# Expert layers: where the first two blocks of the second dispatch are turned

## Chip, cores, metric

The kernel runs on one core of a Trainium2 chip. The metric is the device time of one execution in microseconds; the profile's span runs from the first to the last instruction of one profiled execution. Names: PE is TensorE, DVE is VectorE, ACT is ScalarE, POOL is GpSimd, SP is SyncE, which here only issues DMAs.

## What is computed

Four residual layers over `x` of shape (2, 1024, 128): causal attention with 16 heads, a mixture of experts, windowed attention with 8 heads, and the same mixture of experts again, each on a layer norm of its input. The change touches the two expert layers:

```python
scores = einsum('bsd,nd->bsn', x, Wr) + br           # 8 experts
w      = softmax(scores)
idx    = top_k(scores + biases, 2)                    # two experts for each token
val    = w[idx] / sum(w[idx])
h      = x @ Wl1[n] + bl1[n]                          # 128 -> 512, halves a and b
y      = (silu(a) * b) @ Wl2[n] + bl2[n]              # 256 -> 128
out    = sum over the two picked experts of val * y
```

## The kernel before, in words

Each expert layer is a stage, `moe(0)` and `moe(1)`. The tokens of a batch are one dispatch, so a stage has two. For a dispatch DVE works out a slot for every pair of token and expert; POOL scatters the normed rows to these slots in DRAM (`expert_rows`, 16 indirect DMAs, L1003), sorted by expert and padded to blocks of 128 rows. There are BLOCKS = 23 blocks to a dispatch and 46 to a stage. SP loads the rows of a dispatch back into `block_rows` with four DMAs of 3, 5, 7 and 8 blocks (`load_blocks`, L902), once all its scatters have landed. It does that at the plan's entry LOAD, which for the second dispatch stands behind step 21 (BLOCKS - 2), and the same queue stores every block's result (L907).

A stage runs in steps from -2 to 47, and all engines walk through the same plan (`moe_plan`), each with an in-order queue. In step n PE does, in this order: the up products of block n (eight, L1953, in two halves), the down product of block n - 2 (L1958, counted as four matmuls), and the turn (transpose) of the rows of block n + 2 (`turn_rows`, L1949). `X_AHEAD = 2` and `DOWN_LAG = 2` are these distances. `turn_rows` waits for the chunk of rows (`s_rows_in`) where a block is the first of its chunk, and for the copy of the block turned before it (`s_bt_c`), because all turns write to the same place of PSUM bank 3. ACT does in step n: silu of block n (L1283), the copy of the turned rows of block n + 2 to `block_t` (`rows_copy_t`, L1260), and the copy of the expert's up weights for block n + 2 (`place_weights`, L1273). DVE gates block n (L1544), adds the bias to the down product of block n - 2 (L1554), and for a second dispatch copies the other half of the weights of block n + 2 (L1565).

So the turn of block 23, the first of the second dispatch, stands at the end of step 21, and the turn of block 24 at the end of step 22; steps 21 and 22 multiply blocks 21 and 22 of the first dispatch. In the second stage the same blocks are numbers 69 and 70 of the whole count.

At step 26 POOL begins to gather the results of the first dispatch (L1013, 16 indirect DMAs), when all of them are stored; DVE adds them to `x_rolled` in steps 34 and 40 (L1454). The results of the second dispatch are gathered after the stage.

Of the kernel before, what the change touches and what calls it, by code (L numbers as in the profile page):

```python
# [171 lines left out]
BLOCKS = (PICKS * TOKENS + EXPERTS * (P - 1)) // P  # L172
BLOCK_ROWS = BLOCKS * P
PAIR_BLOCKS = BATCH * BLOCKS
# [11 lines left out]
DOWN_LAG, X_AHEAD = 2, 2  # L186


def moe_plan(m):

    d, g = 2 * m, (1 + 2 * m) * QUADS
    beside = {2: [("NORMALISE", g + 2)], 3: [("TURN", g + 2), ("NORMALISE", g + 3)],
              4: [("ROUTER", g + 2), ("TURN", g + 3)], 5: [("ROUTER", g + 3)]}
    if m == 0:
        beside.update({-2: [("FINISH", 0)], -1: [("FINISH", 1)], 0: [("FINISH", 2)], 1: [("FINISH", 3), ("NSTATS", g + 2)]})
        beside[2].append(("NSTATS", g + 3))
    else:
        beside[-2] = [("NSTATS", g + 3)]
    for k in range(3):
        beside.setdefault(5 + k, []).append(("ROUTE", d + 1))  # L200
    beside[7].append(("EXP", d + 1))
    beside[8] = [("RANK", d + 1)]
    beside[9] = [("SLOTS", d + 1)]
    beside[10] = [("SLOTS", d + 1), ("SCATTER", d + 1)]
    beside[11] = beside[12] = [("SLOTS", d + 1)]
    beside[BLOCKS + 1] = beside[BLOCKS + 2] = [("WEIGH", d + 1)]
    beside[BLOCKS - 2] = [("LOAD", d + 1)]
    beside[BLOCKS + 3] = [("GATHER", 2 * d), ("GATHER", 2 * d + 1)]
    beside[34], beside[40] = [("COMBINE", 2 * d)], [("COMBINE", 2 * d + 1)]
    if m == 0:  # L210
        beside[4].append(("B_CONST", 0))
        beside[35] = [("NSTATS", 2 * QUADS)]
        beside[41] = [("NORMALISE", 2 * QUADS)]
        beside[42] = [("TURN", 2 * QUADS), ("NSTATS", 2 * QUADS + 1)]
        beside[43] = [("B_QK", 0), ("B_BIAS", 0)]
        beside[44], beside[45] = [("B_K_MASK", 0)], [("B_K_MASK", 1), ("NORMALISE", 2 * QUADS + 1)]
        beside[46] = [("B_V", 0), ("B_BIAS", 1)]
    plan = [("LOAD", d)]
    for step in range(-X_AHEAD, PAIR_BLOCKS + DOWN_LAG):
        plan += [("STEP", step)] + beside.get(step, [])  # L220
    plan += [("GATHER", 2 * d + 2), ("GATHER" if m else "GATHER_SOME", 2 * d + 3)]
    if m == 1:
        plan += [("COMBINE", 2 * d + 2), ("COMBINE", 2 * d + 3)]
    return plan


def block_at(m, step, ahead):

    at = step + ahead
    return PAIR_BLOCKS * m + at if 0 <= at < PAIR_BLOCKS else None  # L230
# [36 lines left out]
POOL_QUADS = (QUADS, QUADS + 1, 3 * QUADS)  # L267
B_PLAN = b_plan()
MOE_PLANS = [moe_plan(m) for m in range(2)]


# [15 lines left out]
def build(nc, x, w_q, w_k, w_v, w_proj, b_proj, select, b_in_wt, b_in_b, b_in_b_t, b_out_wt, b_out_b,  # L287
          wr_t, br, wl1, bl1_t, wl2, bl2, biases, ident, ident_bf, causal, key_rows,
          head_mask, order, before, rank_consts, out):
    with ExitStack() as ctx:  # L290
# [250 lines left out]
        def load_experts(eng, engine_type, d):  # L541

            eng.wait_ge(s_experts, d + 1)
            return nc.values_load_multi_w_load_instructions(packed_s[0:1, d % 2, :], engines=[engine_type], bass_reorder=False)[1]
# [6 lines left out]
        def by_act(k):  # L551

            return k // BLOCKS % 2 == 0
# [547 lines left out]
        def _(act):  # L1101
# [79 lines left out]
            def ctx_finish(k):  # L1181

                act.wait_ge(s_ctxf_t, k + 1)
                if k == 0:
                    act.wait_ge(s_ring1, RING1["PROJECT", 0, 1] + 1)
                nc.scalar.copy(ctx_t[:, k * QCOLS:(k + 1) * QCOLS], ps[:, 6, :]).then_inc(s_ctxf, 1)
                if k == 0:
                    nc.scalar.copy(ctx_t[:, TOKENS:TOKENS + ROLL], ps[:, 6, 0:ROLL]).then_inc(s_ctxf, 1)
# [5 lines left out]
            def dispatch(kind, n):  # L1194
                if kind == "TURN":
                    norm_copy(act, n)
                if kind == "EXP":
                    router_exp(n)
# [43 lines left out]
            def b_q_copy(c):  # L1242
                act.wait_ge(s_bqk, 2 * c + 1)
                if c >= 2:
                    act.wait_ge(s_bs, QT * (c - 1))
                nc.scalar.activation(bq_s[:, c % 2, :], ps[:, b_banks(c)[0], :], ACT.Identity, bias=b_bin[:, 0:1])\
                    .then_inc(s_bq_c, 1)

            def b_k_mask(c, masks):
                act.wait_ge(s_bconst, 1)  # L1250
                act.wait_ge(s_bqk, 2 * c + 2)
                for h in masks:
                    nc.scalar.activation(bk_s[c % 2][:, h, :], ps[:, b_banks(c)[1], :], ACT.Identity,
                                         bias=mask_bias[:, h:h + 1], scale=mask_s[:, h:h + 1]).then_inc(s_bk_c, 1)
# [31 lines left out]
            def moe(m):  # L1286
                for kind, n in MOE_PLANS[m]:
                    if kind == "FINISH" and n < 2:
                        ctx_finish(n)
                    if kind == "STEP":  # L1290
                        for stage, ahead in ((silu, 0), (rows_copy_t, X_AHEAD), (place_weights, X_AHEAD)):
                            k = block_at(m, n, ahead)
                            if k is not None:
                                stage(k)
                    if kind == "B_QK":
                        b_q_copy(n)
                    if kind == "B_K_MASK":
                        b_k_mask(n // 2, range(2 * (n % 2), 2 * (n % 2) + 2))
                    dispatch(kind, n)

            moe(0)

            def b_exp(p):
# [15 lines left out]
            for kind, n in B_PLAN:  # L1319
# [9 lines left out]
                if kind == "O":  # L1329
                    b_ot_copy(n)  # L1330
            moe(1)


# [319 lines left out]
        def _(pe):  # L1653
# [288 lines left out]
            def turn_rows(k):  # L1942
                d, i = divmod(k, BLOCKS)
                for j, (lo, _) in enumerate(CHUNKS):
                    if i == lo:
                        pe.wait_ge(s_rows_in[d % 2][j], 16 * (d // 2 + 1))
                if k:
                    pe.wait_ge(s_bt_c, k)
                nc.tensor.transpose(ps[:, 3, 0:P], block_rows[d % 2][:, i, :], ident_s[:]).then_inc(s_bt, 1)  # L1949

            def up(k, c):
                bank = UP_BANKS[k % 2][c // HALF_TILES]
                return nc.tensor.matmul(ps[:, bank, c % HALF_TILES * P:(c % HALF_TILES + 1) * P],  # L1953
                                        w1_block[:, k % W_BUFS, c * P:(c + 1) * P], x_t[:, k % X_BUFS, :],
                                        start=True, stop=True)

            def down(k, f):
                return nc.tensor.matmul(ps[:, 5, 0:P], hidden[:, k % HIDDEN_BUFS, f, :], flat(of_expert(w2_s, packs, k)[:, :, f, :]),  # L1958
                                        start=f == 0, stop=f == HALF_TILES - 1)

            def block_step(m, step):

                u, d, x = block_at(m, step, 0), block_at(m, step, -DOWN_LAG), block_at(m, step, X_AHEAD)
                if u is not None:
                    pe.wait_ge(s_bt_c, u + 1)
                    pe.wait_ge(s_w1_a, u + 1)
                    if u >= 2:
                        pe.wait_ge(s_silu, HALF_TILES * (u - 1))
                    for c in range(HALF_TILES):
                        ins = up(u, c)  # L1970
                    ins.then_inc(s_up_a, 1)
                    if u >= 2:
                        pe.wait_ge(s_gate, HALF_TILES * (u - 1))
                    if not by_act(u):
                        pe.wait_ge(s_w1_b, u // BLOCKS // 2 * BLOCKS + u % BLOCKS + 1)
                    for c in range(HALF_TILES, UP_TILES):
                        ins = up(u, c)
                    ins.then_inc(s_up_b, 1)
                if d is not None:
                    if d % BLOCKS == 0:  # L1980
                        packs[d // BLOCKS] = load_experts(pe, mybir.EngineType.PE, d // BLOCKS)
                    if d:
                        pe.wait_ge(s_y_c, d)
                    if d == PAIR_BLOCKS:
                        pe.wait_ge(s_badd, QUADS)
                    for f in range(HALF_TILES):
                        pe.wait_ge(s_gate, HALF_TILES * d + f + 1)
                        ins = down(d, f)
                    ins.then_inc(s_down, 1)
                if x is not None:  # L1990
                    turn_rows(x)

            def b_qk(c):
                b, col = quad_cols(c)
# [209 lines left out]
```

## Time and profile before

| what | value |
|---|---|
| median of 3 runs | 626.83 us (626.0 to 628.42) |
| profiled execution | 627.63 us, span 625.7 us |
| PE busy | 475.7 us, 76% of the span |
| DVE busy | 414.1 us, 66% |
| ACT busy | 357.1 us, 57% |
| POOL busy | 230.1 us, 37% |
| mean granted TensorE clock | 0.899 of full speed |

The page gives for each engine its busy time, the chain of work that ended last, and groups of instructions by source line with the idle time before them and what ended it. An arrow `<-` in brackets names what an engine waited for. The first expert stage lies at about 289 to 406 us of the span, the second at about 496 to 597 us, with the windowed attention between them.

### The profile page before, as it was taken

Reading aid. Unit: us, or ns where it says so; the run is one execution under the profiler, and the core shown is the slowest. Engines: PE = TensorE matmul, PEld = TensorE weight load, DVE = VectorE, ACT = ScalarE, POOL = GpSimd, SP = SyncE. Lnnn points to the kernel's source line nnn. Section 1 sums busy time; section 2 is a strip of 40 time slices with the busy share of each in tenths; the row PEclk is TensorE's granted clock in tenths of the full one; section 3 lists DMA queues with packets and bytes.
Section 4 is the critical chain, followed back from the end, with each engine's and each line's share of the span. In section 5 each row is a group of like instructions: output and inputs, shape, how many; then the busy total and the mean of one; then the engine's idle time right before and its main releaser. Section 6 shows DMA issues by size and latency. Waiting matters only on the chain.

```text
span 625.7 us, 12840 instructions
## 1 busy us (share of the span) xinstructions
PE 475.7 (76%) x4083; PEld 298.4 (48%) x4084; DVE 414.1 (66%) x1041; ACT 357.1 (57%) x862; POOL 230.1 (37%) x318
## 2 busy tenths in 40 slices
PE   1678988898898899787788698768657597788800
PEld 0244232333333423224788698646345496688800
DVE  3697888888879689621656378775776466457712
ACT  1457777677767657586467366555332287656500
POOL 2307242321305323741306355264406403627054
PEclk9997999999999969898879799997785799979965
DMA  7460855108260200130002522011001401244212
GB/s 129 105 180 19 166 159 160 53 2 124 33 202 17 55 0 9 38 99 25 14 21 77 144 73 73 28 48 28 0 2 39 127 23 47 87 130 106 61 44 69
DMA packets 60048, 44.06 MB, mean 70 GB/s; under 512 B 7940, under 2 KB 56452, under 8 KB 59972
## 3 DMA queue, kind: packets, MB, share of 16 engines
q1 hardware_dynamic: 55888, 34.85, 22.5%
q0 software_dynamic: 4096, 8.40, 4.7%
q8 instruction: 35, 0.57, 0.4%
q14 instruction: 29, 0.24, 0.1%
HBM read 22.45 MB, written 20.58 MB: 69 GB/s over the span
## 4 chain that ended last, share of the span: by engine, by line
PE 40%; issue 19%; POOL 16%; DVE 10%; ACT 8%; DMA 5%; SPq 1%; DVEq 1%; POOLq 0%; ACTq 0%
PE ps L1786 10%; POOL expert_rows L1003 8%; PE ps L1767 7%; PE ps L1953 6%; ACT probs L1163 5%; POOL block_rows L1013 4%; PE ps L1958 4%; PE ps L1732 4%; DVE tile_max L1396 2%; DVE x_rolled L1454 2%; DMA x_rolled<-in_x 1%; PE ps L1746 1%; DMA block_rows<-expert_rows 1%; DMA expert_rows<-x_normed,slot 1%; PE ps L1949 1%
## 5 line engine op out<-in xcount | busy, mean ns | idle before, releaser
L1396 DVE TENSOR_REDUCE tile_max<-ps 128x2 f32<-128x1024 f32 (+1 forms) x144 | 172.1, 1221 | 31.5 <-PE ps L1746 23.0
L1163 ACT ACTIVATE probs<-ps 128x512 f32<-128x512 f32 (+1 forms) x320 | 154.9, 560 | 64.9 <-PE ps L1767 64.7
L1953 PE MATMUL ps<-block_t,w_of_block 128*128 128x128 f32 x736 | 108.0, 295 | 0.8 <-issue 0.8
L1953 PEld LDWEIGHTS ps<-block_t,w_of_block 128*128 128x128 f32 x736 | 100.0, 211 | 1.7 <-issue 1.6
L1767 PE MATMUL ps<-stacked_k_q 54*128 54x512 bf16 (+3 forms) x384 | 84.1, 342 | 20.1 <-ACT probs L1163 18.3
L1544 DVE SCALAR_TENSOR_TENSOR hidden<-ps,b_of_block,silu 128x128 f32<-128x128 f32 x184 | 56.1, 345 | 62.5 <-ACT silu L1283 38.7
L1003 POOL DMA_INDIRECT expert_rows<-x_normed,slot x64 | 62.9, 982 | 86.9 <-DVE slot L700 44.3
L1013 POOL DMA_INDIRECT block_rows<-expert_results,slot x64 | 61.0, 954 | 70.7 <-DMA expert_results<-y_s 52.3
L1786 PE MATMUL ps<-probs,v_ones 128*9 128x512 f32 (+3 forms) x768 | 80.2, 506 | 5.1 <-ACT ctx_s L1171 3.9
L1958 PE MATMUL ps<-w_s,hidden 128*128 x368 | 65.3, 302 | 22.9 <-DVE y_s L1554 22.2
L987 POOL TENSOR_SCALAR_AFFINE_SELECT probs<-probs 128x512 f32<-128x512 f32 x64 | 39.9, 634 | 111.5 <-ACT probs L1163 111.2
L1732 PE MATMUL ps<-stacked_k_q 51*128 51x512 bf16 (+3 forms) x384 | 70.0, 342 | 11.0 <-DVE tile_max L1396 7.4
L1767 PEld LDWEIGHTS ps<-stacked_k_q 54*128 54x128 bf16 x384 | 23.6, 95 | 104.7 <-ACT probs L1163 82.0
L1958 PEld LDWEIGHTS ps<-w_s,hidden 128*128 128x128 f32 x368 | 51.0, 200 | 30.9 <-issue 28.9
L1260 ACT COPY block_t<-ps 128x128 f32<-128x128 f32 x92 | 24.4, 266 | 69.2 <-PE ps L1949 68.9
L1283 ACT ACTIVATE silu<-ps,b_of_block 128x128 f32<-128x128 f32 x184 | 57.2, 362 | 6.0 <-PE ps L1953 5.8
L1273 ACT COPY w_of_block<-w_s 128x512 f32 (+1 forms) x92 | 47.2, 513 | 3.5 <-PE ps L1953 1.8
L1949 PE MATMUL ps<-ident_s,block_rows 128*128 128x128 f32 x92 | 27.3, 297 | 14.4 <-DMA block_rows<-expert_rows 13.4
L1554 DVE TENSOR_TENSOR y_s<-ps,b_s 128x128 f32<-128x128 f32 x92 | 26.3, 285 | 11.6 <-PE ps L1958 10.3
L1454 DVE SCALAR_TENSOR_TENSOR x_rolled<-block_rows,pick_weight,x_rolled 128x128 f32<-128x128 f32 x64 | 18.8, 347 | 20.9 <-DMA block_rows<-expert_results,slot 20.5
L1732 PEld LDWEIGHTS ps<-stacked_k_q 51*128 51x128 bf16 x384 | 20.2, 97 | 22.2 <-DVE tile_max L1396 12.5
L596 POOL TENSOR_TENSOR rstd<-var_eps,minus_half 128x4 f32<-128x4 f32 x12 | 12.3, 1028 | 49.6 <-DVE var_eps L576 34.4
(162 smaller groups left out, 605.6 us busy)
## 6 DMA issues: line engine op xcount, KB each, us to landing
qk_parts<-scratch SPq DMA_DIRECT2D x48, 128.0 KB, 2.4
expert_results<-y_s SPq DMA_DIRECT2D x92, 64.0 KB
expert_rows<-zeros SPq DMA_DIRECT2D x2, 1472.0 KB, 9.6
stacked_k_q<-qk_parts SPq DMA_DIRECT2D x8, 288.0 KB, 10.2
w_s<-in_wl SPq DMA_DIRECT2D x1, 2048.0 KB, 10.0
block_rows<-expert_rows SPq DMA_DIRECT2D x4, 512.0 KB, 6.4
block_rows<-expert_rows SPq DMA_DIRECT2D x4, 448.0 KB, 5.3
stacked_k_q<-qk_parts SPq DMA_DIRECT2D x16, 96.0 KB, 2.7
```

Source lines behind the costliest of these rows:

```text
L1003: nc.gpsimd.indirect_dma_start(xd[b], bass.IndirectOffsetOnAxis(ap=slot_s[:, b, k, t:t + 1], axis=0), xn[:, b * BTILES + t, :], None).then ...
L1013: nc.gpsimd.indirect_dma_start(block_rows[b][:, k * BTILES + t, :], None, yd[b], bass.IndirectOffsetOnAxis(ap=slot_s[:, b, k, t:t + 1], ax ...
L1163: nc.scalar.activation(probs[:, k % PROBS, h, 0:w], ps[:, ring2_bank(entry), 0:w], ACT.Exp, scale=A_SCALE).then_inc(s_ring2_read, 1)
L1273: nc.scalar.copy(w1_block[:, k % W_BUFS, 0:cols], flat(of_expert(w1_s, packs, k)[:, :, 0:cols])).then_inc(s_w1_a, 1)
L1283: nc.scalar.activation(silu_s[:, k % 2, f, :], ps[:, UP_BANKS[k % 2][0], f * P:(f + 1) * P], ACT.Silu, bias=b1_block[:, d % 2, f, i:i + 1] ...
L1396: nc.vector.tensor_reduce(dst, src, AX.X, ALU.max, negate=True).then_inc(s_ring1_read, 1)
L1544: nc.vector.scalar_tensor_tensor(out=hidden[:, k % HIDDEN_BUFS, f, :], in0=ps[:, UP_BANKS[k % 2][1], f * P:(f + 1) * P], scalar=b1_block[: ...
L1732: ins = nc.tensor.matmul(ps[:, bank + g, at:at + w], q_rows[b][rows, i // QT, pair, i % QT * P:(i % QT + 1) * P], k_rows[b][rows, pair, ke ...
L1767: ins = nc.tensor.matmul(ps[:, ring2_bank(entry), at:at + w], k_rows[b][rows, 2 * hg + l, j * P:(j + 1) * P], q_rows[b][rows, c, 2 * hg + ...
L1786: ins = nc.tensor.matmul(ps[32 * h:32 * h + VCOLS, 6, q:q + w], v_s[:, b * TILES + j, hg * GROUP + h, :], probs[:, k % PROBS, h, at:at + w ...
L1953: return nc.tensor.matmul(ps[:, bank, c % HALF_TILES * P:(c % HALF_TILES + 1) * P], w1_block[:, k % W_BUFS, c * P:(c + 1) * P], x_t[:, k % ...
L1958: return nc.tensor.matmul(ps[:, 5, 0:P], hidden[:, k % HIDDEN_BUFS, f, :], flat(of_expert(w2_s, packs, k)[:, :, f, :]), start=f == 0, stop ...
```

## The change

In step 23 (`BLOCKS`) of each stage PE first turns the rows of blocks 23 and 24, and then goes on with the step as before, whose last entry is the turn of block 25. Steps 21 and 22 turn no rows. ACT's copies of the turned rows follow: the copies of blocks 23 and 24 stand at the start of step 23, ahead of its silu. The copies of the weights for blocks 23 and 24 stay in steps 21 and 22. All other steps are as they were.

```diff
+def rows_at(m, step):
+
+    if step == BLOCKS:
+        return [PAIR_BLOCKS * m + BLOCKS + n for n in range(X_AHEAD)], [block_at(m, step, X_AHEAD)]
+    return [], [] if BLOCKS <= step + X_AHEAD < BLOCKS + X_AHEAD else [block_at(m, step, X_AHEAD)]
@@ ACT, moe(m) @@
-                        for stage, ahead in ((silu, 0), (rows_copy_t, X_AHEAD), (place_weights, X_AHEAD)):
-                            k = block_at(m, n, ahead)
-                            if k is not None:
-                                stage(k)
+                        first, last = rows_at(m, n)
+                        u, x = block_at(m, n, 0), block_at(m, n, X_AHEAD)
+                        for k in first:
+                            rows_copy_t(k)
+                        if u is not None:
+                            silu(u)
+                        if x is not None:
+                            for k in last:
+                                rows_copy_t(k)
+                            place_weights(x)
@@ PE, block_step(m, step) @@
-                u, d, x = block_at(m, step, 0), block_at(m, step, -DOWN_LAG), block_at(m, step, X_AHEAD)
+                u, d = block_at(m, step, 0), block_at(m, step, -DOWN_LAG)
+                first, last = rows_at(m, step)
+                for x in first:
+                    turn_rows(x)
...
-                if x is not None:
-                    turn_rows(x)
+                for x in last:
+                    if x is not None:
+                        turn_rows(x)
```

## Rows read from the trace of the kernel before

**Rows 1.** PE's waits: line <- releaser: us in total, times, longest.
```profile
PE ps L1949 <- DMA block_rows<-expert_rows: 13.4, 3, 5.2
```
**Rows 2.** Timeline, first stage: start, us, engine, line, operation, count, [idle before <- releaser].
```profile
347.49 0.62 ACT L1273 COPY w_of_block<-w_s 128x512 f32 x1
...
348.04 0.71 PE L1958 MATMUL ps<-w_s,hidden 128*128 x4
...
349.04 0.29 DVE L1554 TENSOR_TENSOR y_s<-ps,b_s 128x128 f32<-128x128 f32 x1
349.25 0.96 POOL L1003 DMA_INDIRECT expert_rows<-x_normed,slot  x1 [0.30 <-issue]
350.21 0.29 DVE L1565 COPY w_of_block<-w_s 128x256 f32 x1 [0.87 <-issue]
351.50 2.08 SPq L902 DMA_DIRECT2D block_rows<-expert_rows  x4
...
353.93 0.47 PE L1949 MATMUL ps<-ident_s,block_rows 128*128 128x128 f32 x1 [5.18 <-DMA block_rows<-expert_rows]
...
354.20 1.92 PE L1953 MATMUL ps<-block_t,w_of_block 128*128 128x128 f32 x8
...
356.97 1.91 PE L1953 MATMUL ps<-block_t,w_of_block 128*128 128x128 f32 x8
...
358.68 0.95 PE L1958 MATMUL ps<-w_s,hidden 128*128 x4
...
359.58 1.06 PE L1953 MATMUL ps<-block_t,w_of_block 128*128 128x128 f32 x8
...
360.56 0.71 PE L1958 MATMUL ps<-w_s,hidden 128*128 x4
...
361.21 0.61 PE L1953 MATMUL ps<-block_t,w_of_block 128*128 128x128 f32 x4
```
**Rows 3.** Windows: stretch, length, PE busy (instructions), granted clock, DMA share, GB/s.
```profile
348.70:352.50 3.80, 0.04 (x1) 1.00 0.19 61
352.60:359.30 6.70, 5.37 (x25) 0.50 0.85 234
359.40:363.00 3.60, 3.60 (x30) 1.00 0.12 36
547.20:553.90 6.70, 4.88 (x23) 0.50 0.84 235
492.60:502.60 10.00, 5.70 (x23) 0.50 0.56 157
333.00:334.80 1.80, 0.00 (x0) 1.00 0.21 73
```
**Rows 4.** Timeline of PE around the second stage's step 21.
```profile
543.21 0.71 PE L1958 MATMUL ps<-w_s,hidden 128*128 x4
549.01 0.47 PE L1949 MATMUL ps<-ident_s,block_rows 128*128 128x128 f32 x1 [5.09 <-DMA block_rows<-expert_rows]
...
552.05 1.92 PE L1953 MATMUL ps<-block_t,w_of_block 128*128 128x128 f32 x8
...
556.04 1.06 PE L1953 MATMUL ps<-block_t,w_of_block 128*128 128x128 f32 x8
```
**Rows 5.** Timeline of PE, the first turns of the second stage.
```profile
496.35 0.45 PE L1949 MATMUL ps<-ident_s,block_rows 128*128 128x128 f32 x1 [3.13 <-DMA block_rows<-expert_rows]
497.15 0.48 PE L1949 MATMUL ps<-ident_s,block_rows 128*128 128x128 f32 x1 [0.36 <-ACT block_t L1260]
498.44 2.05 PE L1953 MATMUL ps<-block_t,w_of_block 128*128 128x128 f32 x8 [0.81 <-issue]
```
**Rows 6.** Timeline: the gathers of POOL and the first addition of DVE.
```profile
364.27 0.99 POOL L1013 DMA_INDIRECT block_rows<-expert_results,slot  x1 [14.06 <-DMA expert_results<-y_s]
378.50 2.31 DVE L1454 SCALAR_TENSOR_TENSOR x_rolled<-block_rows,pick_weight,x_rolled 128x128 f32<-128x128 f32 x8
599.04 0.94 POOL L1013 DMA_INDIRECT block_rows<-expert_results,slot  x1 [20.66 <-DMA expert_results<-y_s]
```

## The prediction, made blind

> **What bounds the kernel now.** I read the page first: PE is busy for 76% of the span and heads the chain of waits with 40%, with POOL's indirect transfers second. In both stages of the expert layers the chain runs through PE's products, then through POOL's gathers, which wait for the last stored results. Next I asked who PE waited for. Its wait for `block_rows` from the DMA is 13.4 us in three places, the longest 5.2 us [rows 1]; the timelines put the two long ones into the middle of the two expert stages, and the third (3.1 us) at the start of the second stage, where the change does nothing. The reader is to see in [rows 2] why PE stands: the last product of step 21 (L1958) starts at 348.04; the next entry in PE's queue is the turn of block 23, the first block of the second dispatch, and its rows are still being written. POOL's last scatter starts at 349.25, SP can issue the four loads only at 351.50, and the turn comes at 353.93 after 5.18 us of idle time. Behind it in PE's queue stand step 22's products, which need nothing of that dispatch. The second stage repeats this: turn at 549.01 after 5.09 us [rows 4]. The windows by clock show a second price: at 348.7 to 352.5 the granted clock is 1.00 while PE stands, then it is 0.50 (1.2 GHz) from 352.6 to 359.3, and again from 547.2 to 553.9 [rows 3]. A step that takes 1.63 us at 2.4 GHz (359.58 to 361.21) takes 2.77 us there (354.20 to 356.97) [rows 2].
>
> **The change, part by part.** (1) *Work put under the wait.* Steps 21 and 22 end without a turn, so PE goes on from step 21's product to step 22. Its eight up products need block 22 turned and its weights copied (L1273 begins at 347.49, 0.62 us), so they start near 348.6. Step 22's down product waits for y_s of the block before (349.04 + 0.29 = 349.33) and for gates that are long done: near 349.6, with 0.7 us to run. PE then stands from about 350.3 to 353.93, 3.6 us instead of 5.2. The scatters, the slots and the four loads are not touched: POOL's queue is the same, and SP issues the loads ahead of the store of step 22's result both before and after. So the rows land at the same moment.
>
> (2) *What comes back behind the rows.* Before, PE did at 353.93: turn, up 22, down 20, turn, up 23 at 356.97. Now: turn of 23, ACT's copy, turn of 24 (it waits for that copy, as both use one PSUM bank), up 23. The start of the second stage has just this sequence at the low clock: turn at 496.35, next turn at 497.15, so 0.80 us from one to the other [rows 5]. From a turn to the first up product it is 0.27 us (353.93 to 354.20). Up 23 starts at 353.93 + 0.80 + 0.27 = 355.00, which is 1.97 us earlier. The second stage: 549.01 + 1.07 = 550.08 for 552.05, again 1.97 us. Bounds of the exposed turn and copy: 0.60 us (the same at the full clock, my estimate from a turn of 0.27 instead of 0.47) and 1.3 us (the 1.29 us from the second turn at 497.15 to the first product at 498.44 is the worst delay of this kind here, and came from weights that were copied late); I take 0.80, as that row is this very sequence. The 1.3 would cost 0.5 us at each place.
>
> (3) *What the clock takes back.* The low stretch ended at 359.3 to 359.4 and 553.9, after some 5 us of unbroken products. I take it to end at the same moment, as PE's work begins again at the same moment. Then the 1.97 us won are filled with later products that now run at 1.2 GHz. First stage: up 23 at 355.00, up 24 at 355.00 + 2.77 = 357.77, its down product 1.71 us later (356.97 to 358.68) at 359.48, next up product 0.65 us later (360.56 to 361.21) at 360.13, against 361.21: 1.08 us are left. Second stage: up products at 550.08 and 552.85; at 553.9 they have run 1.05 of 1.71 us, the other 0.66 us shrink by 1.63/2.77 to 0.39; plus 0.65, the next ones start at 554.94 against 556.04 [rows 4]: 1.10 us are left.
>
> (4) *Edits costed at nothing.* ACT and DVE copy the weights of blocks 23 and 24 while PE waits (DVE's copy is already at 350.21, ACT's had been behind the turn's copy); the cover is the 3.6 us of idle PE, and if it were gone ACT's 0.4 us copy would be late once. ACT's two row copies go ahead of step 23's silu, which waits for products that come later anyway. DVE's gate and result of step 22 fall into the wait as well. SP stores that result right behind its four loads, about 4 us earlier: 64 KB more beside some 1.5 MB, while the next chunk of rows is not needed before step 24, near 360. No instruction is added.
>
> (5) *Does it reach the end?* After the first place PE goes nearly unbroken to the end of the stage. POOL's gathers start at 364.27, released by the store of block 22's result, which moves with the products; DVE's first addition of gathered rows (378.50) shows no wait in front of it, and both its step and its gathers move alike. In the second stage the last gathers start at 599.04, released by the last stored result [rows 6]; from there a fixed 26.7 us lead to the end of the span. So the gains add: 1.08 + 1.10 = 2.2 us. The profiled execution took 627.63 us (span 625.7 and 1.9 around it) and would come to 625.4; it lies 0.8 above the median of the runs, 626.83, which goes to 624.6.
>
> The Trainium skill bears on part 3: "TensorE: Matmul & The Clock Gate", Part 1, What's actually happening, says that the return to the full clock is a budget of time and not a number of matmuls. By that rule part 3 holds and the sum stays 2.2 us; were it a number of matmuls, the first rival's 3.9 us would follow. The two low stretches here can't decide it, since they held almost equal work (25 and 23 products and turns [rows 3]).
>
> **The rivals.**
> *The whole lead survives.* If the clock returns after as much work as before, or a little earlier, the 1.97 us stay at both places: 3.9 us, 622.9. For it: PE has less idle time before the rows. Against: the return came after nearly the same time at both places.
> *The clock does not fall at all.* PE now stands 3.6 us. A wait of 1.8 us (333.0 to 334.8) left the clock at 1.00 [rows 3], but it fell after 3.8 us of the wait at 348.7. Then up 23 starts near 353.93 + 0.60 + 0.11 = 354.64, two fast steps bring the next to 357.90 against 361.21: 3.3 us twice, 620.2. That fits only if 3.6 us is just too short, and other short breaks (494 to 496, 3.1 us) lie wholly in a low stretch.
> *Slower.* Right at the return PE now has a gap behind the first turn, where before it had unbroken products. At the start of the second stage such gaps (496.35 to 498.44) went with a low stretch of 10 us (492.6 to 502.6), for 6.8 us at the other two places. If the gap holds the clock down 3.4 us longer, each place loses 3.4 x (1 - 1.63/2.77) = 1.4 us, more than the 1.1 it won: 627.4. It decides from 2.7 us of longer low clock at each place. Against it: the gap here is about 0.4 us of idle engine, there it was 0.36 and 0.81 and three microseconds of idle stood inside the low stretch.
> *Absorbed.* POOL's run of 16 gathers or DVE's additions could set the pace of the stage behind, or the clock in the windowed attention could fall at another place: 626.8. Against it: no wait of DVE in front of 378.50, and both ends hang on stored results.
> That the change does not do what it says (rows landing later because of the earlier store) would show as a turn later than 353.9; I see nothing that moves it.
>
> **How the numbers follow.** Forecast case 50% (its own range 623.8 to 625.4, from the exposed copy's bounds and half a microsecond of clock at each place), whole lead 20%, clock stays up 5%, slower 10%, absorbed 13%, others 2%. Predicted time 624.6 us. Range 622.4 to 626.9: it leaves out the case without a fall of the clock, the worse half of the slower case and the tails. Half a percent, 3.1 us, is about what a measurement of this kernel can tell from no change. Below 623.7 lie three quarters of the whole-lead case, the case of the clock that stays up, and a tail of the forecast: 0.23. Above 630.0 only an accumulation of the slower case: 0.03. Within: 0.74.
>
> **What would show it.** Part 1: step 22's up and down products between 348.6 and 350.4, ahead of the wait for rows, and a wait of about 3.6 us at each place. Part 2: two turns 0.8 us apart and up products 1.1 us behind the rows. Part 3: the low clock ending some 5.4 us behind the rows. Part 5: from the landing of the rows to POOL's first gather 9.2 to 9.3 us instead of 10.34, and 26.7 us from the first gather of the last dispatch to the end. It is wrong if the rows land later, if DVE begins to wait for gathered rows in step 34, or if the low clock lasts a stretch longer or does not come.

## The result, and the profile after

In 20 executions of each kernel, taken in turn, the changed kernel has a median of 627.93 us and a mean of 625.5, the kernel before 628.23 and 627.7. Single executions of the changed kernel lie between 615.8 and 635.8 us, those of the kernel before between 623.8 and 630.5. The ratio is 0.986 (0.983 to 0.989); it compares only the executions within 1.5% of the fastest one of each kernel, and that leaves out the slower half of the changed one's (from 627 us up) and next to none of the other's, so the means are the fairer measure here. In three repeats the ratios were 0.9966 (0.9937 to 0.9995), 0.992 (0.987 to 0.997) and 0.996 (0.992 to 1.000), and the means lay 0.7, 3.1 and 2.1 us below. Weighted over all 48 executions the change wins 2.0 us in the mean, with a standard error of about 0.8.

The profiled execution of the changed kernel took 628.89 us, longer than the one of the kernel before (627.63), at nearly the same mean clock (0.898 for 0.899). So the two traces can't be compared end to end; they have to be compared stretch by stretch. PE's timeline at the first stall, against [rows 2] (start, us, engine, line, operation, count, [idle before <- releaser]):

```profile
348.96 1.06 PE L1966 MATMUL ps<-block_t,w_of_block 128*128 128x128 f32 x8
349.94 0.71 PE L1971 MATMUL ps<-w_s,hidden 128*128 x4
350.48 1.06 PE L1966 MATMUL ps<-block_t,w_of_block 128*128 128x128 f32 x8
351.57 0.71 PE L1971 MATMUL ps<-w_s,hidden 128*128 x4
356.21 0.48 PE L1962 MATMUL ps<-ident_s,block_rows 128*128 128x128 f32 x1 [3.94 <-DMA block_rows<-expert_rows]
357.05 0.47 PE L1962 MATMUL ps<-ident_s,block_rows 128*128 128x128 f32 x1 [0.36 <-ACT block_t L1267]
357.32 1.92 PE L1966 MATMUL ps<-block_t,w_of_block 128*128 128x128 f32 x8
```

The step does what it says. Step 22's products (350.48 and 351.57) run ahead of the wait, which is 3.94 us instead of 5.18. The two turns stand 0.84 us apart, and the up products start 1.11 us behind the first of them. The same at the second stall, against [rows 4]:

```profile
547.75 0.71 PE L1971 MATMUL ps<-w_s,hidden 128*128 x4
551.76 0.33 PE L1962 MATMUL ps<-ident_s,block_rows 128*128 128x128 f32 x1 [3.30 <-DMA block_rows<-expert_rows]
552.44 0.33 PE L1962 MATMUL ps<-ident_s,block_rows 128*128 128x128 f32 x1 [0.36 <-ACT block_t L1267]
552.61 1.08 PE L1966 MATMUL ps<-block_t,w_of_block 128*128 128x128 f32 x8
```

The granted clock in windows, against [rows 3] (stretch, length, PE busy (instructions), granted clock, DMA share, GB/s):

```profile
355.60:362.20 6.60, 5.63 (x25) 0.50 0.78 217
396.60:399.80 3.20, 3.20 (x16) 0.50 0.09 26
547.90:553.40 5.50, 1.84 (x14) 1.00 0.58 174
553.60:556.90 3.30, 3.30 (x18) 0.50 0.88 227
```

Two things are new. At the second stall the clock is still up when the rows land (551.76) and falls for one short stretch only behind it. And there is a low stretch at 396.6, late in the first stage, where PE is busy throughout; the first trace of the kernel before has none there (later traces of it do, e14 and e15 below). POOL's gathers, against [rows 6]:

```profile
365.71 1.00 POOL L1020 DMA_INDIRECT block_rows<-expert_results,slot  x1 [13.42 <-DMA expert_results<-y_s]
411.41 1.02 POOL L1020 DMA_INDIRECT block_rows<-expert_results,slot  x1 [3.79 <-DMA expert_results<-y_s]
559.60 1.00 POOL L1020 DMA_INDIRECT block_rows<-expert_results,slot  x1 [11.70 <-DMA expert_results<-y_s]
600.17 0.94 POOL L1020 DMA_INDIRECT block_rows<-expert_results,slot  x1 [20.67 <-DMA expert_results<-y_s]
```

From the turn of block 23 to the first gather it is 9.50 us now (10.34 before), but from there to the next dispatch's gather 45.70, where the kernel before had 44.06 (364.27 to 408.33). At the second stall it is 7.84 us instead of 9.49, and the way from there to the last gather is the same (40.57 and 40.54).

These stretches can be read in every trace. The table holds them for all traces, in us: (a) when SP issues the second dispatch's load, first stage; (b) from that load to the first gather; (c) from there to the second dispatch's gather; (d) the windowed attention, to the next scatter; (e) to the scatter after it; (f) from the second stage's load to its first gather. From that scatter to the load it is 21.8 to 21.9 us in all of them.

| kernel | a | b | c | b + c | d | e | f |
|---|---|---|---|---|---|---|---|
| before, first trace | 351.50 | 12.77 | 44.06 | 56.83 | 63.66 | 52.53 | 12.11 |
| before (e2) | 350.61 | 12.72 | 44.07 | 56.79 | 63.60 | 52.40 | 12.21 |
| before (e14) | 352.39 | 11.78 | 45.74 | 57.52 | 62.36 | 53.59 | 12.22 |
| before (e15) | 350.34 | 11.85 | 45.74 | 57.59 | 62.56 | 53.95 | 12.03 |
| changed, first trace | 353.59 | 12.12 | 45.70 | 57.82 | 63.67 | 52.36 | 10.31 |
| changed (e1) | 347.74 | 11.59 | 45.71 | 57.30 | 65.28 | 53.80 | 10.95 |
| changed (e9) | 344.10 | 11.55 | 44.05 | 55.60 | 63.79 | 53.56 | 10.48 |
| changed (e10) | 350.69 | 12.06 | 45.71 | 57.77 | 63.46 | 53.10 | 10.57 |
| first stage only (e3) | 350.35 | 12.08 | 45.70 | 57.78 | 65.38 | 53.52 | 12.40 |
| first stage only (e11) | 346.29 | 11.52 | 44.06 | 55.58 | 61.58 | 52.92 | 11.59 |
| second stage only (e4) | 351.97 | 13.06 | 44.08 | 57.14 | 63.75 | 53.23 | 10.35 |
| changed + delay (e5) | 352.43 | 12.03 | 45.89 | 57.92 | 65.41 | 53.65 | 11.04 |
| before + delay (e6) | 351.99 | 11.76 | 49.43 | 61.19 | 63.76 | 52.36 | 12.10 |
| before + 1 product (e13) | 349.50 | 11.81 | 45.92 | 57.73 | 65.44 | 53.00 | 12.46 |
| changed, 22 fillers (e7) | 348.90 | 11.08 | 43.52 | 54.60 | 66.69 | 52.36 | 10.29 |
| before, 34 fillers (e8) | 348.21 | 13.14 | 44.21 | 57.35 | 66.91 | 52.33 | 12.92 |
| e7 + 6 in two steps (e12) | 352.77 | 10.86 | 43.83 | 54.69 | 67.05 | 52.31 | 10.32 |
| the same again (e16) | 350.29 | 11.01 | 43.77 | 54.78 | 65.33 | 53.65 | 10.30 |
| 14 fillers + 6 (e17) | 351.78 | 9.65 | 44.10 | 53.75 | 65.18 | 52.32 | 9.32 |
| 14 fillers (e18) | 351.06 | 9.49 | 44.26 | 53.75 | 65.16 | 52.11 | 9.75 |

### The profile page after: what moved, and what is told of

Its sections match the earlier page's. It is cut to its first block, busy times and chain, and to the rows that moved or that the text cites. A ratio compares the mean times of both kernels' runs of the same rounds, so it can differ in the third digit from the quotient of the medians.

```text
span 626.9 us, 12841 instructions
## 1 busy us (share of the span) xinstructions
PE 476.8 (76%) x4084; PEld 293.5 (47%) x4084; DVE 413.4 (66%) x1041; ACT 357.4 (57%) x862; POOL 231.7 (37%) x318
## 2 busy tenths in 40 slices
DMA packets 60048, 44.06 MB, mean 70 GB/s; under 512 B 7940, under 2 KB 56452, under 8 KB 59972
## 4 chain that ended last, share of the span: by engine, by line
PE 41%; issue 18%; POOL 14%; DVE 12%; ACT 8%; DMA 5%; SPq 1%; DVEq 0%; POOLq 0%; ACTq 0%
PE ps L1799 10%; POOL expert_rows L1010 8%; PE ps L1780 7%; PE ps L1966 7%; ACT probs L1170 5%; PE ps L1971 4%; PE ps L1745 3%; POOL block_rows L1020 3%; DVE tile_max L1409 3%; DVE x_rolled L1467 2%; DMA x_rolled<-in_x 1%; PE ps L1962 1%; PE ps L1759 1%; DMA block_rows<-expert_rows 1%; DMA expert_rows<-x_normed,slot 1%
## 5 line engine op out<-in xcount | busy, mean ns | idle before, releaser
L1966 PE MATMUL ps<-block_t,w_of_block 128*128 128x128 f32 x736 | 104.5, 288 | 0.8 <-issue 0.8
L1966 PEld LDWEIGHTS ps<-block_t,w_of_block 128*128 128x128 f32 x736 | 96.3, 204 | 1.7 <-issue 1.6
L1010 POOL DMA_INDIRECT expert_rows<-x_normed,slot x64 | 63.9, 999 | 82.2 <-DVE slot L707 44.2
L1799 PE MATMUL ps<-probs,v_ones 128*9 128x512 f32 (+3 forms) x768 | 82.6, 520 | 5.7 <-ACT ctx_s L1178 3.6
L1745 PE MATMUL ps<-stacked_k_q 51*128 51x512 bf16 (+3 forms) x384 | 68.5, 337 | 10.4 <-DVE tile_max L1409 6.6
```

Source lines behind the costliest of these rows:

```text
L1010: nc.gpsimd.indirect_dma_start(xd[b], bass.IndirectOffsetOnAxis(ap=slot_s[:, b, k, t:t + 1], axis=0), xn[:, b * BTILES + t, :], None).then ...
L1745: ins = nc.tensor.matmul(ps[:, bank + g, at:at + w], q_rows[b][rows, i // QT, pair, i % QT * P:(i % QT + 1) * P], k_rows[b][rows, pair, ke ...
L1799: ins = nc.tensor.matmul(ps[32 * h:32 * h + VCOLS, 6, q:q + w], v_s[:, b * TILES + j, hg * GROUP + h, :], probs[:, k % PROBS, h, at:at + w ...
```

## The experiments

**Both kernels again (e1, e2).** No edit.

> The changed kernel once more. Theory A (the change wins some 1.1 us at each of the two stalls, and the spread of 616 to 636 us comes from where the low stretches of TensorE's clock fall in the whole program): times again between 615 and 636, mean some 2 us below the kernel before, two waits for rows of 3.3 to 3.9 us in the trace. Rival B (the kernel is really some 8 us faster, 619, and the slow executions were disturbed from outside): most executions near 616 to 619. Rival C (the change itself sends the clock down at more places behind it): the trace shows more low stretches behind 350 us than the kernel before has, and none more ahead of it.

> The kernel before against itself. Theory A: 624 to 630 us, ratio 1, and its trace shows low stretches of the clock at partly other places than the first trace did, with the time up or down by the same amount. Rival B: the same times, low stretches at the same places.

The changed kernel: 12 executions from 619.1 to 633.0 us, mean 624.6, standard deviation 3.9. The kernel before: 12 from 623.4 to 629.4, mean 625.3, deviation 1.7; ratio to itself 0.9996 (0.9975 to 1.0017), which is what the comparison can resolve. Rival B falls: the executions don't sit near 616 to 619. The waits for rows are 3.7 and 3.4 us (3.94 and 3.30 in the first trace). Rival C is half right: there is a low stretch at 389.8 us that the first two traces of the kernel before don't have. The trace of e2 repeats the first one within 0.2 us in columns b to f, so two traces alike did not yet show that the kernel before has another form.

**One stage at a time (e3, e4).** One line more in `rows_at`, with `m != 1` in the other kernel:

```diff
 def rows_at(m, step):

+    if m != 0:
+        return [], [block_at(m, step, X_AHEAD)]
     if step == BLOCKS:
```

> The change in the first expert stage alone; the second stage as before. Theory A: half the gain, mean 1.1 us below the kernel before, and a spread as wide as that of the whole change if it comes from the clock ahead of or behind the stage. Rival C: if the first stage's change makes the spread, it is here in full (616 to 636); if the second's, times stay within 623 to 631.

> The change in the second expert stage alone. Theory A: mean 1.1 us below the kernel before; nothing ahead of 546 us differs from the kernel before, so a spread wider than its 624 to 630 could only arise in the last 80 us. Rival C as for the first stage alone: the wide spread is in one of the two.

First stage alone: 620.3 to 635.7, mean 625.4, deviation 5.1, ratio 0.9945 (0.9917 to 0.9972); by the means, 625.4 for 625.3, nothing is won, where 1.1 us was expected. Second stage alone: 622.6 to 629.0, mean 626.1, deviation 2.0, ratio 1.0007 (0.998 to 1.003). The spread belongs to the change in the first stage, as rival C had it: five of these twelve executions lie below 622 us and none of the second stage's, nor any of the kernel before in any round (lowest 622.45). The traces part the gains cleanly: each has its own stage's shorter stretch (b, f) and the other stage's old one. The second stage's 1.8 us in column f don't show in the mean of e4 against 625.3 of its round, 0.8 us on the wrong side with a standard error of 0.6; I have no reason for that but the scatter of the stretches ahead, and count it as a miss.

**The same work, later (e5, e6).** Eight up products repeated in the changed kernel, seventeen in the kernel before, in step 28 of the first stage:

```diff
+                    if u == BLOCKS + 5:
+                        for _ in range(8):
+                            up(u, 0)
                     for c in range(HALF_TILES):
                         ins = up(u, c)
```

> The changed kernel with eight up products of block 28 repeated (step 28 of the first stage), which delays everything behind by about 1.1 us, what the change had won there. Theory A (place): what the first stage's change adds to the spread comes from where the work behind it falls against the low stretches of TensorE's clock; with the old places restored the times are those of the kernel before again, 623 to 630 us with a standard deviation near 1.7 us, the low stretch near 390 to 397 us is gone, and from the first gather to the last dispatch's gather in the stage it is 44.1 us + 1.1. Rival C (content): it is the new order of turns itself that makes the spread; it stays at 4 to 6 us with 618 to 634 us.

> The kernel before with seventeen up products of block 28 repeated, a delay of about 2.3 us. Theory A (place): shifting the work behind the first stage is enough to change where the clock falls, with none of the change in it: spread of 4 to 6 us, mean 1 to 3 us above the kernel before, and single executions below 622. Rival C: mean 2.3 us above the kernel before, standard deviation still 1.7 us.

I had mis-read the price of a product: each one shows as two matmuls (a step's x8 group is four up products), so a repeated one costs 0.22 us. The delays were 1.8 and 3.7 us. e5: column c is 45.89 with the low stretch near 395 us gone, which is 44.06 + 1.83: the 1.65 us between 44.06 and 45.70 are that low stretch and nothing else. Its spread is 3.1 us (mean 626.7 against 625.7 in its round), between the two expectations. e6: seven executions, mean 630.2 against 625.7, deviation 2.0, none below 622; here the low stretch near 395 was present (column c is 45.7 + 3.7). With 3.7 us added the mark of 622 becomes some 626, and the lowest of the seven was 627.5; seven executions say little, as only 14 of the changed kernel's 48 lie below 622. A shift alone was not seen to bring the wide spread, so theory A about the place did not stand as I had put it.

**The clock held over the waits (e7, e8, e12).** Products of the identity, which feed nothing, ahead of the wait for rows:

```diff
+            def keep_busy(count):
+                for _ in range(count):
+                    nc.tensor.matmul(ps[:, 3, P:2 * P], ident_s[:], ident_s[:], start=True, stop=True)
...
             def turn_rows(k):
                 d, i = divmod(k, BLOCKS)
+                if d % 2 and i == 0:
+                    keep_busy(22)
```

In e8 there are 34 of them in the kernel before, written to another PSUM bank and behind a wait for silu; in e12, besides the 22, six repeated up products in steps 35 and 41, where PE waits 1.7 us for DVE's additions.

> The changed kernel with 22 products of the identity ahead of the wait for rows at both places, 3 us of work under a wait of 3.3 to 3.9 us: they feed nothing and are there to hold the clock up. The clock stays at 1.00 over both waits; the stretch from the rows' turn to POOL's first gather shrinks from 9.2-9.5 us to about 7.5 us in the first stage and from 7.8-8.4 us to about 7.5 us in the second. Theory A: 2 to 4 us of local gain, of which the total may show more or less with the clock's fall behind.

> The kernel before with 34 such products ahead of both waits for rows, 4.6 us of work under a wait of 5.1 us. The clock stays up; from the rows' turn to the first gather 10.3 us become about 8.2 us, 9.5 us become about 8.2 us in the second stage. Theory A: the clock was worth about 2 us here and the order of turns 1 us; a rival that puts the whole local price on the order of turns expects 10.3 us to stay.

> The changed kernel with the clock held over both waits for rows (22 products of the identity), and six more up products in steps 35 and 41, where PE waits 1.7 us for DVE's additions. Theory A: the stretch between the gathers stays at 43.5 to 44.1 us whether or not the clock would fall near 390 us, since it can't fall there; mean 623.4 us like the version without the six, or up to 1.6 us lower if that one still lost the clock there in some executions. Rival: the extra products delay the steps, 0.8 us each, 625 us.

e7: mean 623.4 against 625.7, ratio 0.995 (0.993 to 0.998). e8: 628.5, ratio 1.004 (1.001 to 1.007). e12: 622.4 against 627.1, ratio 0.988 (0.984 to 0.991), but 0.9925 by the means. PE's timeline of e7 at the first stall shows the mistake in the count:

```profile
347.49 5.08 PE L1957 MATMUL ps<-ident_s 128*128 128x128 f32 x44
352.40 0.27 PE L1968 MATMUL ps<-ident_s,block_rows 128*128 128x128 f32 x1
353.03 0.33 PE L1968 MATMUL ps<-ident_s,block_rows 128*128 128x128 f32 x1 [0.36 <-ACT block_t L1267]
353.20 1.06 PE L1972 MATMUL ps<-block_t,w_of_block 128*128 128x128 f32 x8
```

22 products are 44 matmuls and 5.08 us, and no wait for the rows is left in front of the turn: SP had issued the load at 348.90, so the rows were there some 1.0 us earlier (2.4 to 2.6 us from load to turn elsewhere). In e8 34 products took 7.8 us, some 2.1 us too many. From the turn to the first gather it is 7.6 us in e7 and 8.6 in e8 (352.78 to 361.35), for 10.34 in the kernel before: the rival that put the whole local price on the order of turns falls. The low stretch between the gathers is gone and column c is 43.5 to 44.2 in all three. What they win ahead of the windowed attention they partly lose inside it: column d is 66.7 to 67.1 us, the longest of all (65.3 in e16, which is e12 again).

**More traces (e9, e10, e11).** The changed kernel twice and the first stage alone once.

> The changed kernel again, for the trace of one more execution, as single times lie between 616 and 636 us. Theory A: the work from rows to results is the same in every execution (first stage: turn to first gather 9.2 to 9.5 us, first gather to the next dispatch's 45.7 us), and fast and slow executions part in stretches with no step of the change in them: ahead of the first stall (its turn at 350 to 356 us so far) and in the windowed attention (63.7 or 65.3 us from the gather to the scatter so far). Rival D: a fast execution shows one of the two waits for rows gone or the step order itself running faster, below 9 us or below 44 us in these stretches.

> As the run before it, one more execution; a time below 620 would show where the 5 to 10 us lie. Theory A: at least 3 us of it in the windowed attention or ahead of the first stall; rival D: in the stages.

> The change in the first stage alone, one more execution (single times 620 to 636 so far). Theory A: 45.7 us between the two gathers again, with a low stretch of 3.4 us near 390 to 397 us, and the rest of the difference in the windowed attention. Rival D: the stretch between the gathers differs between executions.

e9's profiled execution has a span of 616.6 us, e11's 617.2, the shortest of all traces. Theory A holds for where most of it lies: the load is issued at 344.1 and 346.3 us, 7.4 and 5.2 us ahead of the kernel before, with no changed instruction ahead of it; e11 has also the shortest windowed attention, 61.6 us. But both expectations failed in one point: column c is 44.05 and 44.06, so the stretch between the gathers is not the same in every execution. Where it is 44.06 the clock did not fall in it.

```profile
386.00:400.00 14.00, 11.04 (x106) 1.00 0.11 31
```

That is e9's window. The windowed attention by the granted clock, e11 first, then the first trace of the kernel before, then e12:

```profile
401.90:463.40 61.50, 43.55 (x488) 0.89 0.07 19
```

```profile
408.30:472.00 63.70, 46.62 (x490) 0.84 0.07 18
```

```profile
407.50:474.50 67.00, 51.89 (x490) 0.74 0.07 17
```

The same 488 to 490 matmuls, at a mean clock of 0.89, 0.84 and 0.74, in 61.5, 63.7 and 67.0 us: this stretch follows the clock, and by up to 5.5 us.

**Does the part ahead vary in the kernel before too (e13, e14, e15)?** e13 repeats one up product of block 28, 0.22 us; e14 and e15 are the kernel before.

> The kernel before with a single up product of block 28 repeated: 0.13 us, a change too small to matter by itself. Theory A (the wide spread comes from where the work behind the first stage falls): mean within 0.5 us of the kernel before and the same standard deviation of about 2 us, none below 622. Rival E (any edit of PE's program, however small, sends executions into other patterns of the clock from the start on): a spread of 4 to 5 us and single executions below 622.

> The kernel before for one more trace. Theory A as it now stands (what lies ahead of the first stall varies in both kernels alike): the turn of block 23 somewhere in 347 to 356 us, and 245 us from it to the last dispatch's gather. Rival E: the turn at 353 to 355 us as in all traces of the unchanged first stage so far (353.9, 353.0, 354.6, 354.5), while the changed ones lie at 346.8 to 356.2.

> As the run before it: one more trace of the kernel before, with the same two expectations.

e13: mean 626.6 against 626.1, deviation 2.9, none of twelve below 623.5: this small edit of PE's program did not send executions below 622. The turns of e14 and e15 come at 354.9 and 352.9 us, about where rival E had them. e14 and e15 brought what I had not looked for: the kernel before, too, comes in two forms. In these two executions its clock was low for 3.4 us at the first stall and not 6.8, and low again near 395 us. The windows of e14, then PE's timeline:

```profile
354.40:357.60 3.20, 2.66 (x13) 0.50 1.04 288
357.80:361.00 3.20, 3.20 (x27) 1.00 0.44 119
395.40:398.60 3.20, 3.20 (x13) 0.50 0.10 26
```

```profile
354.94 0.47 PE L1949 MATMUL ps<-ident_s,block_rows 128*128 128x128 f32 x1 [5.44 <-DMA block_rows<-expert_rows]
355.20 1.92 PE L1953 MATMUL ps<-block_t,w_of_block 128*128 128x128 f32 x8
356.91 1.00 PE L1958 MATMUL ps<-w_s,hidden 128*128 x4
357.74 0.27 PE L1949 MATMUL ps<-ident_s,block_rows 128*128 128x128 f32 x1
357.85 1.06 PE L1953 MATMUL ps<-block_t,w_of_block 128*128 128x128 f32 x8
...
393.61 0.71 PE L1958 MATMUL ps<-w_s,hidden 128*128 x4 [1.70 <-DVE y_s L1554]
...
395.12 1.78 PE L1953 MATMUL ps<-block_t,w_of_block 128*128 128x128 f32 x8
396.69 1.06 PE L1958 MATMUL ps<-w_s,hidden 128*128 x4
```

At the stall step 22 is over at 357.85, 2.65 us behind its start, and step 23 runs at the full clock, where [rows 2] have both at half. That wins 1.0 us in column b, and the low stretch behind the wait of 393.61 costs 1.7 us in column c. In the first trace of the same kernel the same wait, as long, left the clock up:

```profile
393.69 0.71 PE L1958 MATMUL ps<-w_s,hidden 128*128 x4 [1.70 <-DVE y_s L1554]
```

```profile
390.00:396.00 6.00, 4.08 (x35) 1.00 0.08 25
396.00:400.00 4.00, 4.00 (x27) 1.00 0.13 37
```

**The fillers again, and fitted (e16, e17, e18).** e16 is e12 once more; e17 has 14 products of the identity in place of 22, e18 the 14 without the six in steps 35 and 41.

> The version with the clock held over both waits and in steps 35 and 41 once more. If its gain of 1.2% is real it comes again at 0.985 to 0.993 of the kernel before; if it was the luck of where executions fell, 0.995 to 1.00, as for the version without the six products.

> The trace of the version with 22 products of the identity showed that each takes 0.23 us (two matmuls of 0.11), not 0.13: 5.1 us, some 1.1 us more than the wait they were to fill. Here 14 of them (3.2 us) at both waits, and the six up products in steps 35 and 41. Theory A: the turn comes at the landing again, 1.1 us earlier at each place with the clock still at 1.00; the mean falls from 622 by up to 2 us to 620 to 621, ratio 0.985 to 0.992. Rival: 3.2 us are too few, the clock falls at one of the two places, and the mean stays at 622 or goes up.

> The 14 products at both waits alone, without the six in steps 35 and 41. Theory A: where the clock falls near 390 to 397 us it costs 1.7 us between the gathers, so this lies 0 to 1.7 us above the version with the six. Rival: equal within 0.5 us, as the clock doesn't fall there once it was held up before.

e16: mean 622.0 against 626.1, ratio 0.994 (0.991 to 0.997): less than the 1.2% of e12, and between the two expectations; by the means the two runs agree (0.9925 and 0.993). e17: 621.3 against 626.0, ratio 0.9925 (0.990 to 0.995), at the edge of what was expected. e18: 620.1, ratio 0.990 (0.987 to 0.994), twelve executions from 616.3 to 623.7. PE in e18 at the first stall, and then the windows over both stalls and near 395 us:

```profile
349.88 3.29 PE L1957 MATMUL ps<-ident_s 128*128 128x128 f32 x28
353.55 0.33 PE L1968 MATMUL ps<-ident_s,block_rows 128*128 128x128 f32 x1 [0.39 <-DMA block_rows<-expert_rows]
354.24 0.33 PE L1968 MATMUL ps<-ident_s,block_rows 128*128 128x128 f32 x1 [0.36 <-ACT block_t L1267]
354.40 1.06 PE L1972 MATMUL ps<-block_t,w_of_block 128*128 128x128 f32 x8
```

```profile
348.00:362.00 14.00, 12.35 (x101) 1.00 0.51 145
544.00:558.00 14.00, 12.44 (x102) 1.00 0.52 146
384.00:400.00 16.00, 12.90 (x105) 1.00 0.12 35
```

The clock stays up across both waits. From load to gather it is 9.49 and 9.75 us, against 12.12 and 10.31 in the first trace of the changed kernel. The six products add nothing: without them the clock did not fall near 390 us either, in this trace, and the mean is 1.2 us lower and not higher, with a standard error of 1.0. e18 is 5.8 us below the kernel before in the mean, where the changed kernel without fillers was 2.0 below it in its own rounds; its deviation of 2.8 us is under the 3.2 to 6.7 of the changed kernel.

## Why the prediction was right or wrong

The time forecast was 624.6 us in a range of 622.4 to 626.9; the median was 627.93, outside. By steps:

*Part 1, work under the wait: right.* Step 22's products run from 350.48 to 352.3 ahead of the wait, which is 3.94 and 3.30 us for the forecast 3.6.

*Part 2, the exposed copy: right.* Turn to turn 0.84 us at the low clock (0.80 forecast), turn to up products 1.11 (1.07); at the full clock 0.68 and 0.85.

*Part 3, what the clock takes back: the term that was mis-sized.* I took the low stretch to end at the same moment as before, 5.4 us behind the rows. It ended 6.0 us behind the first turn (362.2 for 356.21) and 5.1 behind the second (556.9 for 551.76). In the first stage the sum held where the low stretch was the long one both before and after: column b averages 12.85 us in the three such traces of the old first stage (first trace, e2, e4) and 11.82 in the six of the new one, 1.03 us won for the 1.08 forecast. But in four other traces of the old stage (e6, e13, e14, e15) the low stretch was the short one and column b 11.8: against them nothing is won. Over seven traces each way (with e5) the mean falls from 12.25 to 11.85, 0.4 us for 1.08. In the second stage column f fell from 12.14 us (mean of the eight traces with the old second stage) to 10.62 (mean of six): 1.5 us for the 1.10 forecast. In two of the six (e1, e5) the low stretch was as long as before and they win the forecast 1.1 (11.0 us); this is e1's:

```profile
546.90:553.50 6.60, 4.60 (x21) 0.50 0.86 238
```

In the other four the clock was still up at the landing, and column f is 10.3 to 10.6. "TensorE: Matmul & The Clock Gate" in the Trainium skill, Part 1, What's actually happening, calls the return a budget of time and run-variable, not a number of matmuls. The traces agree that it is no fixed number, and that it varies: the same program had 25 matmuls in the low stretch of [rows 3] and 13 in that of e14, and it was low for a window of 6.7 us in the one and of 3.2 in the other. I had used the first half of that passage and not the second.

*Part 4, edits costed at nothing: right.* The up products follow the second turn by 0.27 us (357.05 to 357.32), so no copy of the weights was late.

*Part 5, the gains reach the end: a wrong premise, and an open end.* I had PE go "nearly unbroken" to the end of the stage. The waits of the kernel before say otherwise:

```profile
PE ps L1958 <- DVE y_s L1554: 22.2, 21, 1.8
```

Behind one of them the clock can fall. I named the rival "absorbed", with the clock falling at another place, and gave it 13%. Where it doesn't fall the gain is passed on whole: column c is 44.05 and 44.06 us in e9 and e11, 44.06 to 44.08 in the old first stage. In four of the six traces with the changed first stage the clock falls near 395 us, behind the wait for DVE's additions in step 40, and takes 1.65 us, more than was won. But so it does in four of the seven with the old one (e6, e13, e14, e15), there always together with the short low stretch at the stall; no run shows that the change brings it. b + c is 57.3 to 57.8 in the four, 55.6 in the other two, against 56.8 to 57.6 in the four traces of the kernel before. On the mean 57.0 for 57.2: the first stage brings 0.2 us with a standard error of 0.5, too few traces to tell it from nothing or from 1.08. With the second stage's 1.5 that is 1.7 us, which agrees with the 2.0 +- 0.8 us of all executions, and with the 2.2 forecast; the mean of e4 speaks against it. So the mean gain came out near, but partly by luck: the first term too large by up to 0.9 us, the second too small by 0.4.

*How the numbers follow: the step that put the time out of the range.* I took three executions within 0.4% and one trace for the kernel, and gave the range no room for the spread. The kernel before spreads over 622.5 to 632.8 us in the rounds shown here, the changed one over 615.8 to 635.8. A median of 626.83 stood for one of 628.23: from the latter the forecast gain of 2.2 us leads to 626.0, inside the range. The rest is the shape: the 20 executions of the changed kernel fall into two clusters, 9 from 615.8 to 622.8 and 11 from 627.1 to 635.8, with the median at the lower edge of the upper one, so a step to the other cluster moves it by several us. It moved by 0.3 us where the mean moved by 2.2.

*The rivals.* The slower one (a gap that holds the clock down) fell: the low stretch at these waits is some 6.7 us or 3.3, never 10. The clock that does not fall came true only in part: it stood at 1.00 at the landing in the second stage, and fell behind it. What that rival priced at 3.3 us for each place, order and clock together, was measured with the fillers of e18 against the first trace of the kernel before: 3.3 us in the first stage (12.77 to 9.49) and 2.4 in the second (12.11 to 9.75). Beyond the change it is 2.6 us (12.12 to 9.49) and 0.6. The Trainium skill, "TensorE: Matmul & The Clock Gate", Why this matters for your kernels, advises against idle gaps between bursts of matmuls, as the clock falls behind them. e18 agrees, with a clock of 1.00 over both stalls, and shows that products of no use under a wait pay. In e14 the clock fell behind a wait of only 1.70 us, so a short gap is no safeguard.

*What stays open.* The load of column a is issued at 349.5 to 352.4 us in the seven traces of kernels with the old first stage and no filler, and at 344.1 to 353.6 in the seven with the new one, though no instruction that it waits for differs. What differs ahead of it is the clock. PE up to the load, in e9 and in the first trace of the changed kernel:

```profile
0.00:344.10 344.10, 275.48 (x2442) 0.98 0.33 79
0.00:353.60 353.60, 285.26 (x2443) 0.94 0.31 77
```

The same matmuls took 275.5 us at a mean clock of 0.98 and 285.3 at 0.94, which is the lead of e9. e9 and e11 are the two traces of executions below 622 us, and both have most of their lead there. e8, the kernel before with fillers, had its load at 348.2 us, so an early load is not bound to the new order of turns. A delay (e6) and a repeated product (e13) did not bring executions below 622. Why the kernels with the changed first stage reach the favourable form more often is not shown, and no run tested it alone.

## What to carry to other kernels

Look at a stall's position in the queue: work of the step behind it that needs nothing of it belongs ahead of it, and the two traces price that at one step less one exposed copy, before the clock takes its share. But a microsecond won next to a wait is only as good as the clock behind it; where the low stretches of the granted clock lie behind waits of PE, cover those waits with work (even useless work, fitted to the wait and not beyond it) before polishing the order. And take several traces, and more than three executions, before pricing anything from one.

## What the runs showed of the hardware

One program, unchanged, takes forms that differ by up to 10 us: the changed kernel's traces have spans of 616.6 us (e9) and 626.9 (first trace). Such stretches go with the granted clock: the same 488 to 490 matmuls of the windowed attention take 61.5 us at a mean clock of 0.89 (e11) and 67.0 us at 0.74 (e12). That nothing else adds to the difference is not shown. The clock fell at 395.3 us in e14, behind the wait of 1.70 us that ends at 393.61, and stayed up at the same place in the first trace of the same kernel. An fp32 product of 128 x 128 by 128 columns is two matmuls, 0.23 us together at the full clock (x28 in 3.29 us for 14 of them).
